# A graph-attention kernel: two score tasks merged into one, and TensorE's visits taken in pairs

## The diff under test

D and S become one task: the weight block wsd holds the target columns twice and the source columns behind them, so that one set of matmuls gives all rows, and ScalarE makes both the exponentials and the source row from one bank. The maximum of the target rows is moved to the source rows by a shuffle. TensorE takes visits 0 and 1 together, and 4 and 5 together; the tasks between the visits are dealt anew, and H0 and H1 of the next-but-one graph now follow its T tasks (AHEAD). VectorE does the fourth set of weights before the statistics, and the finish after the sixth set; ScalarE and GpSimd have their lists put in a matching order. The weights of a new layer are waited for where H0 stands now. The core of the diff, parts in the order sync, tensor, scalar, vector, gpsimd, host layout:

```diff
-RING = (("den", 0), ("H", 0), ("bk", 0), ("bk", 1), ("bk", 2), ("H", 1), ("H", 2), ("H", 3), ("HT", 0), ("HT", 1),
-        ("HT", 2), ("D", 0), ("S", 0), ("Z", 0), ("C", 0), ("Z", 1), ("Z", 2), ("Z", 3), ("T", 0), ("T", 1), ("T", 2))
+TO_SOURCE = [r - DROWS if DROWS <= r < DROWS + Q else r for r in range(32)]
+
+
+
+AHEAD = (("T", 0), ("T", 1), ("T", 2), ("H", 0), ("H", 1))
+RING = (("den", 0), ("bk", 0), ("bk", 1), ("bk", 2), ("H", 2), ("H", 3), ("HT", 0), ("HT", 1), ("HT", 2), ("D", 0),
+        ("Z", 0), ("C", 0), ("Z", 1), ("Z", 2), ("Z", 3)) + AHEAD
 NR = len(RING)
 
-TASK = {key: n for n, key in enumerate(RING[18:] + tuple(k for k in RING[:18] if k[0] not in ("den", "bk")))}
+TASK = {key: n for n, key in enumerate(AHEAD + RING[4:15])}
...
-                        sp.dma_start(vd[s, Q * c:Q * c + Q, :], vrow[32 * c:32 * c + Q, :]).then_inc(v_out, 16)
+                        sp.dma_start(vd[s, Q * c:Q * c + Q, :], vrow[32 * c + DROWS:32 * c + DROWS + Q, :]).then_inc(v_out, 16)
...
+                        pe.wait_ge(w_in, 32 * weights_of[0])
...
-                elif kind in "DS":
-                    if kind == "D":
-                        pe.wait_ge(task_free, g * NTASK + TASK["HT", 2] + 1)
+                elif kind == "D":
+                    pe.wait_ge(task_free, g * NTASK + TASK["HT", 2] + 1)
                     for c in range(KC):
-                        last = nc.tensor.matmul(bank[32 * c:32 * c + 32, :], wsd[:, c, int(kind == "S"), :], thT[:, c, :],
+                        last = nc.tensor.matmul(bank[32 * c:32 * c + 32, :], wsd[:, c, :], thT[:, c, :],
                                                 start=True, stop=True, tile_position=(0, 32 * c))
...
                     attend(i, s, 0)
+                    attend(i, s, 1)
                     if not nxt:
                         pe.wait_ge(task_free, (i + 1) * NTASK)
-                    tasks(*RING[0:5])
-                    attend(i, s, 1)
-                    tasks(*RING[5:11])
+                    tasks(*RING[0:9])
                     attend(i, s, 2)
-                    tasks(*RING[11:13])
+                    tasks(("D", 0))
                     attend(i, s, 3)
-                    tasks(*RING[13:15])
+                    tasks(*RING[10:14])
                     attend(i, s, 4)
-                    tasks(*RING[15:17])
                     attend(i, s, 5)
-                    tasks(*RING[17:21])
+                    tasks(*RING[14:20])
...
                 elif kind == "D":
                     act.wait_ge(dmax_ready, g + 1)
-                    last = nc.scalar.activation(rows[0:ROWS, :], bank[0:ROWS, :], ACT.Exp, bias=dm[0:ROWS, 1:2],
-                                                scale=slope[0:ROWS, 0:1])
-                elif kind == "S":
+                    nc.scalar.activation(rows[0:ROWS, :], bank[0:ROWS, :], ACT.Exp, bias=dm[0:ROWS, 2:3],
+                                         scale=slope[0:ROWS, 0:1])
                     at_least(act, v_out, 48 * g)
-                    last = nc.scalar.activation(vrow[0:ROWS, :], bank[0:ROWS, :], ACT.Relu, bias=dm[0:ROWS, 0:1])
+                    last = nc.scalar.activation(vrow[0:ROWS, :], bank[0:ROWS, :], ACT.Relu, bias=dm[0:ROWS, 1:2])
...
-                    tasks(*RING[0:5])
                     open_gate(i, s)
                     copy_acc(i, 0)
-                    tasks(*RING[5:6])
+                    tasks(*RING[0:9])
                     if prev:
                         exps(i - 1)
-                    tasks(*RING[6:13])
+                    tasks(("D", 0))
                     copy_acc(i, 1)
-                    tasks(*RING[13:15])
+                    tasks(("Z", 0), ("C", 0))
                     if nxt:
                         convert_mask(i + 1, 1 - s, 0, loads(i + 1 + off, 1 - s))
+                    tasks(("Z", 1), ("Z", 2))
+                    if nxt:
+                        convert_mask(i + 1, 1 - s, 1, None)
                     if nxt == 2:
                         normalize(i + 2, s)
-                    tasks(*RING[15:17])
-                    if nxt:
-                        convert_mask(i + 1, 1 - s, 1, None)
                     copy_acc(i, 2)
                     copy_den(i)
-                    tasks(*RING[17:21])
+                    tasks(*RING[14:20])
...
-                nc.vector.tensor_scalar(dm[0:ROWS, 1:2], dm[0:ROWS, 0:1], nslope[0:ROWS, 0:1], None, ALU.mult).then_inc(dmax_ready, 1)
+                met(dve)
+                nc.vector.stream_shuffle(dm[0:ROWS, 1:2], dm[0:ROWS, 0:1], TO_SOURCE).then_inc(dmax_moved, 1)
+                dve.wait_ge(dmax_moved, i + 2)
+                nc.vector.tensor_scalar(dm[0:ROWS, 2:3], dm[0:ROWS, 1:2], nslope[0:ROWS, 0:1], None, ALU.mult).then_inc(dmax_ready, 1)
...
                     weights(i, s, 0)
                     weights(i, s, 1)
+                    weights(i, s, 2)
+                    if prev:
+                        invert_dens(i - 1)
+                    weights(i, s, 3)
                     if nxt == 2:
                         stats(i + 2, s)
-                    if prev:
-                        invert_dens(i - 1)
-                    weights(i, s, 2)
-                    weights(i, s, 3)
-                    if prev:
-                        finish(i - 1, 1 - s)
                     if nxt:
                         dmax(i, s)
                     weights(i, s, 4)
                     weights(i, s, 5)
+                    if prev:
+                        finish(i - 1, 1 - s)
...
                     skip_product(i, s)
+                    skip_sum(i, s)
+                    if nxt:
+                        values(i + 1, 1 - s)
                     if prev:
                         result(i - 1, 1 - s, off)
-                    skip_sum(i, s)
                     if nxt:
                         add_h(i + 1, 1 - s)
-                        values(i + 1, 1 - s)
                         bias_z(i + 1, 1 - s)
...
-            wsd[l, E * r:E * r + E, c, 0, r] = wsd[l, E * r:E * r + E, c, 0, Q + r] = a(g + "w_dst")[h, :, 0]
-            wsd[l, E * r:E * r + E, c, 1, r] = a(g + "w_src")[h, :, 0]
+            wsd[l, E * r:E * r + E, c, r] = wsd[l, E * r:E * r + E, c, Q + r] = a(g + "w_dst")[h, :, 0]
+            wsd[l, E * r:E * r + E, c, 2 * Q + r] = a(g + "w_src")[h, :, 0]
```

More of the change, by code:

```diff
@@ L104, in program @@
         wcat = sb("wcat", [P, KC, 2 * D])
-        wsd = sb("wsd", [P, KC, 2, 32])
+        wsd = sb("wsd", [P, KC, 32])
         hbias = sb("hbias", [P, D])
@@ L117, in program @@
         nmr = sb("nmr", [P, NT])
-        dm = sb("dm", [P, 2])
+        dm = sb("dm", [P, 3])
         slope = sb("slope", [P, 1])
@@ L168, in program @@
         dmax_ready = sem("dmax_ready")
+        dmax_moved = sem("dmax_moved")
         relu_done = sem("relu_done")
@@ L243, in walk, with gat_periods @@
             gat(B, 2, B)
-        def gat_periods(eng, first, layers, pre, period, drain, new_layer, new_hbias):
+        def gat_periods(eng, first, layers, pre, period, drain, new_weights=None, new_zbias=None, new_hbias=None):
             pre(first)
@@ L255, in gat_periods @@
                 if layer < layers - 1:
+                    if new_weights is not None:
+                        new_weights()
                     period(base + B - 2, 0, True, 2)
-                    new_layer(base + B, layer + 1)
+                    if new_zbias is not None:
+                        new_zbias()
                     period(base + B - 1, 1, True, 2)
                     period(base + B, 0, True, 2)
-                    new_hbias(base + B + 1, layer + 1)
+                    if new_hbias is not None:
+                        new_hbias()
             end = first + layers * B
@@ L264, in gat_periods, with bank_of @@
             drain(end - 1, 1)
-        def bank_of(pos, s):
-            return ring[(s * NR + pos) % 2]
+        def bank_of(pos):
+            return ring[pos % 2]
         def mha_units(eng, pre, at, drain):
@@ L297, in weights_in @@
                     sp.dma_start(wcat[:, :, :], gat_w[layer].rearrange("(c p) n -> p c n", p=P)).then_inc(w_in, 16)
-                    sp.dma_start(wsd[:, :, :, :], gat_wsd[layer]).then_inc(w_in, 16)
+                    sp.dma_start(wsd[:, :, :], gat_wsd[layer]).then_inc(w_in, 16)
                 def hbias_load(layer):
@@ L432, in _ @@
             pe.sem_inc(m_out_done, 1)
+            weights_of = [0]
             def free_bank(i, pos, prev):
@@ L447, in free_bank @@
                 else:
-                    g = i + 2 if RING[p][0] == "T" else i + 1
+                    g = i + 2 if RING[p] in AHEAD else i + 1
                     pe.wait_ge(task_free, g * NTASK + TASK[RING[p]] + 1)
@@ L454, in task @@
                 pos = RING.index(key)
-                bank = bank_of(pos, s)
-                g = i + 2 if kind == "T" else i + 1
+                bank = bank_of(pos)
+                g = i + 2 if key in AHEAD else i + 1
                 if not first or n == 2:
```

(71 more changed lines are left out.)

## The computation

```python
h = einsum('bnd,ade->bane', feat_in, W)
th = tanh(h)
attn = einsum(th, w_src) + swapaxes(einsum(th, w_dst), 2, 3)
attn = where(attn >= 0, attn, 0.2 * attn)
attn = softmax(where(~adj, -999.0, attn), axis=-1)
feat_out = elu(einsum('banm,bame->bane', attn, h) + b)
gate = sigmoid(feat_in @ H_w.T + H_b)
return gate * feat_out + (1.0 - gate) * feat_in
```

## Baseline

| | |
|---|---|
| median of 3 runs | 3473.43 us (3472.03 to 3476.98) |
| profiled execution | 3471.67 us, span 3469.9 us |
| granted TensorE clock, mean | 0.986 of full speed |
| PE busy (matmul) | 3270.4 us, 94% |
| DVE busy | 2737.7 us, 79% |
| ACT busy | 1772.2 us, 51% |
| POOL busy | 1683.7 us, 49% |

### Its profile

One profiled execution on the slowest core, in us unless ns is written; L12 is line 12 of the kernel. 1 busy time (PEld: TensorE's weight loads), 2 busy tenths in 40 slices (PEclk: granted clock), 3 DMA queues, 4 the chain that ended last, 5 costly groups with the idle time before them and its releaser, 6 DMA issues.

```text
span 3469.9 us, 57268 instructions
## 1 busy us (share of the span) xinstructions
PE 3270.4 (94%) x18816; PEld 1555.6 (45%) x18816; DVE 2737.7 (79%) x4990; ACT 1772.2 (51%) x3249; POOL 1683.7 (49%) x924
## 2 busy tenths in 40 slices
PE   7999999985999999999999799999999999999996
PEld 3444444433555555555555344444443444444442
DVE  4898988984667667767666388999888988988986
ACT  3454445434666566666565244454444445444542
POOL 3555565652333333333333245666655565655555
PEclk9999999998999999999999899999999999999998
DMA  2233333212000100110010223332224333223321
GB/s 102 98 116 115 115 115 115 88 71 84 31 31 31 61 31 31 35 57 31 31 49 19 102 107 116 115 115 93 95 101 133 119 116 116 90 95 103 116 104 65
DMA packets 136254, 291.53 MB, mean 84 GB/s; under 512 B 6624, under 2 KB 115936, under 8 KB 117664
## 3 DMA queue, kind: packets, MB, share of 16 engines
q1 hardware_dynamic: 130096, 280.16, 23.4%
q10 hardware_dynamic: 6000, 9.64, 0.8%
HBM read 238.26 MB, written 51.51 MB: 84 GB/s over the span
## 4 chain that ended last, share of the span: by engine, by line
PE 68%; ACT 3%; issue 2%; DVE 1%; DMA 0%; POOL 0%; POOLq 0%; DVEq 0%; SPq 0%; ACTq 0%
PE bank L469 15%; PE bank L500 10%; PE bank L503 9%; PE bank L602 7%; PE bank L614 5%; PE bank L635 5%; PE bank L623 4%; PE bank L645 4%; PE bank L595 4%; PE bank L525 2%; PE bank L480 2%; PE bank L463 1%; PE bank L475 1%; ACT hb L721 1%; ACT thT L727 1%
## 5 line engine op out<-in xcount | busy, mean ns | idle before, releaser
L1016 DVE SCALAR_TENSOR_TENSOR wts<-vb,ucol,bank 128x512 f32<-128x512 f32 x2304 | 1528.8, 738 | 148.9 <-PE bank L503 130.4
L469 PE MATMUL bank<-wcat,hnT 128*128 128x384 f32 x2304 | 809.8, 498 | 5.1 <-ACT rows L730 2.1
L500 PE MATMUL bank<-wts,negm 128*32 128x512 f32 x4608 | 681.8, 602 | 29.4 <-DVE wts L1016 21.3
L503 PE MATMUL bank<-wts,negm 128*3 128x512 f32 x4608 | 674.0, 596 | 0.0
L469 PEld LDWEIGHTS bank<-wcat,hnT 128*128 128x128 f32 x2304 | 421.7, 191 | 416.2 <-issue 168.3
L1306 POOL TENSOR_SCALAR hn<-ex,rinv 128x512 f32<-128x512 f32 x384 | 265.3, 692 | 673.0 <-DVE rinv L1118 420.0
L1126 DVE COPY wts<-bank 128x512 f32<-128x512 f32 x384 | 260.4, 679 | 174.2 <-PE bank L623 171.6
L1224 POOL TENSOR_TENSOR gate<-zb,zbias 128x1536 f32<-128x1536 f32 x48 | 166.7, 3472 | 411.0 <-ACT zb L725 411.0
L912 ACT ACTIVATE ex<-o,nmax 128x512 f32<-128x512 f32 x384 | 275.8, 718 | 161.6 <-DVE nmax L1110 120.8
L1110 DVE CUSTOM_DVE_ANT_0 o<-bank,negm 128x512 f32<-128x512 f32 x384 | 263.5, 687 | 57.3 <-PE bank L614 38.1
L503 PEld LDWEIGHTS bank<-wts,negm 128*3 128x3 f32 x4608 | 133.9, 86 | 361.4 <-issue 358.7
(11 more groups left out here) (90 smaller groups left out, 4498.1 us busy)
## 6 DMA issues: line engine op xcount, KB each, us to landing
vb<-vd SPq DMA_DIRECT2D x144, 1024.0 KB, 8.2
out<-res SPq DMA_DIRECT2D x64, 768.0 KB, 9.6
xin<-out SPq DMA_DIRECT2D x44, 768.0 KB, 8.4
maskb<-adj_t SPq DMA_DIRECT2D x48, 256.0 KB, 5.2
res<-out SPq DMA_DIRECT2D x16, 768.0 KB, 4.6
xin<-x SPq DMA_DIRECT2D x14, 768.0 KB, 8.5
maskb<-adj SPq DMA_DIRECT2D x16, 256.0 KB, 6.5
xin<-out ACTq DMA_DIRECT2D x4, 768.0 KB, 6.4
```

What stands on the lines that cost most here:

```text
L469: last = nc.tensor.matmul(bank[:, 0:D], hnT[:, c, n * P:(n + 1) * P], wcat[:, c, cols], start=c == 0, stop=c == KC - 1)
L500: nc.tensor.matmul(acc[32 * q:32 * q + 32, :], vals[:, s, t, Q * g + q, :], wts[:, v % 2, tt, q, :], start=t == 0, stop=t == NT - 1, tile_ ...
L503: last = nc.tensor.matmul(den[32 * q:32 * q + GROUPS, :], dden[:, s, t, Q * g + q, 2 - g:5 - g], wts[:, v % 2, tt, q, :], start=g == 0 and ...
L1016: last = nc.vector.scalar_tensor_tensor(out=wts[:, v % 2, tt, q, :], in0=vb[:, Q * g + q, :], scalar=ucol[:, s, t, Q * g + q:Q * g + q + 1 ...
```

## Measured

About level: a run takes 0.47% more time than it did.

| | before | after |
|---|---|---|
| median | 3471.62 us (3467.51 to 3476.98, 6 runs) | 3489.05 us (3484.1 to 3492.37, 6 runs) |
| ratio | | 1.0047, 95% interval 1.0037 to 1.0058 |
| span of the profiled execution | 3469.9 us | 3487.9 us |
| granted TensorE clock, mean | 0.986 | 0.989 |
| steady period of one graph, mean of 11 in the first layer (166 to 682 us) | 46.28 us | 47.08 us |

What follows compares the result with a forecast made beforehand. TensorE was taken to bound the graph-attention stages; a net 0.87 us per graph over 46 graphs gave 40 us, reduced by about 6 us for weights and a few at the finish to near 35 less: 3438 us, range 3405 to 3475.

Steps and rivals of the forecast that it cites:

- the lost cover: H0 directly behind T2 waits for ScalarE's 0.57 us copy, formerly hidden by a visit: 0.7 us lost per graph.
- Two passes of 0.43 us per graph: Score tasks on TensorE: merging D and S cuts four passes to two, 0.87 us less per graph.
- each pair of changes: TensorE switching between narrow visits and full-size tasks: about 0.35 us per pair, two pairs removed, 0.7 us less per graph.
- The rival that was named: VectorE's finish still collides with GpSimd, its loop becomes 46.9 us, paired visits wait for weights: 3505 us; slower had 0.11.
- The finish: VectorE's finish, moved behind the sixth weights, meets an idle GpSimd and shrinks from 4.46 to about 1.7 us.
- The direction "slower": Whole kernel: the outcome that the change makes it slower, given a chance of 0.11.
- The weights of the next layer: At the layer change, H0 needs them earlier in one period: about 6 us lost.
- The ends: Finish of the last graphs starts later: a few us lost.

Runs made afterwards that it cites:

- the kernel with the three edits: Changed kernel with copy_acc 0 behind the turned-back tasks, C ahead of Z0, and visit 5 between T2 and H0: 3411.75 us, ratio to before 0.9823.

## Afterwards

### Why the prediction was wrong

**The main cause.** The forecast was about 35 us less, and the kernel took 17 us more. The new order puts short tasks that share two PSUM banks next to each other, where visits or a projection used to stand between them, and moves one of ScalarE's copies ahead of the emptying of a bank. TensorE then waits three times per graph for ScalarE to empty a bank or to finish a copy. On the trace these waits are 0.91 us (with 0.24 behind it), 0.69 us and 0.38 us. Taking them out one at a time shortened the period of 47.08 us by 0.92, 0.63 (which gives up one of the two pairs of visits) and 0.46 us, and taking out all three shortened it by 1.82 us and brought the time from 3489.05 to 3411.75 us, 1.8% under the kernel before. Without the waits the period is 1.02 us under that of the kernel before, so they are the whole loss, and more.

**The step that failed: pricing the lost cover.** The prediction named one place where a visit no longer hides ScalarE's work (the first projection of the next graph behind the last transposed block) and put 0.7 us on it; the trace shows 0.69 us. It put the other new neighbours in the ring and in ScalarE's list at nothing, without a reason, and two of them cost time. The change moves ScalarE's copy of the first accumulator ahead of the emptying of den's bank (den is the task that turns back the denominators), and that copy waits for a task which TensorE does right after den: 0.92 us per graph, shown by moving that one line back (3489.05 to 3451.77 us). And the second Z projection uses the bank of the first, with only the short transposes of C between: 0.46 us, shown by swapping C and the first projection (3489.05 to 3473.89 us). Both together are 1.38 us per graph. The forecast said 0.87 us less per graph and 0.80 us more was measured, a gap of 1.67 us. The 0.3 us that are left are about what the named place cost beyond its price: the forecast had a net loss of 0.35 us for it (0.7 for the wait, less 0.35 for the pair), and putting visit 5 back there shortened the period by 0.63 us, 0.28 more.

**What the merge gave.** Two passes of 0.43 us per graph were forecast as a plain gain, and in the changed order they are there: the stretch of the score tasks and the visit behind them fell from 5.68 to 4.83 us. But the terms do not simply add. With the merge alone in the old order, the time fell by 8 us only and the period from 46.28 to 46.23 us, since visit 4 then came too early for the weights that VectorE makes behind the maximum (a wait of 0.72 us). With one more projection ahead of visit 4 the same merge gave 3425.65 us, 47 us under the 3472.57 us of the kernel before measured beside it, no less than the 40 us that 0.87 us per graph come to, and without any pairing of visits.

**What the pairs gave.** About 0.35 us was forecast for each pair of changes between narrow visits and full-size tasks. Visits 0, 1, 4 and 5 with their tails took 14.29 us before and 14.01 after, so 0.14 us per pair at the visit's end. The entry behind a projection costs 0.19 us: a block of two projections between visits lasted 4.07 us, and a block of one 2.13 us where the merge was run with more work ahead of visit 4 (402.72 to 404.85). Together that is 0.33 us. The trace agrees with the Trainium skill (TensorEngine Tiling (Array Packing), section "Key Properties"), which says that a change of tiling mode drains TensorE. So the size was about right where projections stand on both sides of the visit. Behind the transposed blocks a pair is worth less, and less than the cover that it removes: with visit 5 put back between the last of them and the projection behind it, the visits took 0.14 us more, the wait of 0.75 us went, and the changed kernel got faster, from 3489.05 to 3464.18 us.

**The rival that was named did not come.** The prediction's way to a slower kernel was VectorE: its finish still colliding with GpSimd, and paired visits waiting for weights. The finish did shrink as forecast, from a median of 4.43 us to 1.75 us, with GpSimd idle beside it. Two lines of the trace, before and after (ns: min, median, max):

```profile
L1028 DVE SCALAR_TENSOR_TENSOR ex<-ex,o x48: 1757/4434/4747, 116.8 to 3458.8; 128x1536 f32<-128x1536 f32 x48
```

```profile
L1042 DVE SCALAR_TENSOR_TENSOR ex<-ex,o x48: 1742/1748/1758, 130.0 to 3476.8; 128x1536 f32<-128x1536 f32 x48
```

The Trainium skill (SBUF — State Buffer, section "🔬 SBUF: two separate sides") says that a VectorE operation with two SBUF inputs and a GpSimd operation that reads SBUF exclude each other for a whole instruction; before the change the finish ended 1.6 us after the GpSimd product beside it, which agrees. But VectorE was not what bound the changed kernel: it waited 3.8 us per graph for a visit and 3.9 us for the score task, so the 2.7 us saved there lie within its idle time (no run puts the finish back alone). The direction "slower" came from waits for ScalarE, an engine that is busy half of the time.

**Ends and boundary.** The weights of the next layer, needed earlier, were put at 6 us: the period across that change went from 52.91 to 58.17 us, 5.3 us more. The ends were forecast a few us later and came earlier: from the last score task to the end of the program it is 76.2 us, and was 80.3. So the steady periods lose some 36 us (43 full periods of 0.84 us, where the prediction counted 46 graphs) and the boundary some 5, and the rest, the filling and draining of the pipeline and the stretch of the multi-head attention, gives some 23 us of that back. The prediction's own terms, 40 less 6 less a few, come nearer to 31 us than to its 35.

### What to carry to other kernels

When short tasks share a small ring of buffers, what stands between two users of one buffer is cover for the engine that empties it. Before tasks are moved together, go through every neighbouring pair of the new order: which engine frees this bank, where does that stand in the freeing engine's list, and does anything ahead of it in that list wait for a task that comes later. A term taken off the longest engine pays only where no other chain, here the maximum and the weights behind it, ends last at the same place.

### What the runs showed of the hardware

The full-size weight load behind a visit comes after 0.81 to 0.86 us without a load in 279 of 282 places before the change and 187 of 190 after it. Within a visit such gaps are 0.3 us, and 0.32 us where the narrow loads of the score task follow a visit. In the kernel with the three edits a lone visit took 3.57 us to what follows (400.52 to 404.09) and the paired visits 7.00 us (415.83 to 422.83), so all that a pair saves at its inner edge is 0.14 us:

```profile
400.52 0.16 PEld L511 LDWEIGHTS bank<-wts,negm 128*32 128x32 f32 x8 [0.55 <-issue]
...
404.09 1.59 PEld L481 LDWEIGHTS bank<-wcat,hnT 128*128 128x128 f32 x6 [0.86 <-issue]
...
415.83 0.16 PEld L511 LDWEIGHTS bank<-wts,negm 128*32 128x32 f32 x8 [0.55 <-issue]
...
422.83 0.42 PEld L536 LDWEIGHTS bank<-ident,denT 128*128 128x128 f32 x4 [0.86 <-issue]
```
